# Token transformer with product-key experts: three steps earlier in their engines' orders, six product places, one-hots in halves

## The edit

Five edits, all in the expert layer. `final` of the half before runs in the middle of `top_pairs`. ScalarE takes the first gelu of the next block after four product parts instead of eight. The first similarity half stands before the last two down pieces, on TensorE and ScalarE. The ring has six places, two of them in a new tile. The two one-hot operations with the weights are made in two halves of 32 pairs, with a semaphore step each, and TensorE waits for the half that it reads.

```diff
--- before.py
+++ after.py
@@ -34,10 +34,10 @@
 GB = 2
 GT = GB * P
 NBLK = TOKENS // GT
-FOLD_AT, SIM_AT, TURN_FIRST, GATE = 7, 14, 7, 8
+FOLD_AT, SIM_AT, TURN_FIRST, GATE, LAST_SIM = 7, 14, 7, 8, 14
 SHIFT, GROUP = 4, 4
 GROUPS = EB // GROUP
-RING = 4
+RING, RING_MORE = 6, 2
 AHEAD = 8
 BQ = EB // 2
 PAIRS = P // 2
@@ -166,7 +166,7 @@
         up_parts = carve(EB, 2, DIM, dt=F16)
         feat_parts = [carve(2, DC * GT, dt=F16)]
         res_row = [carve(DIM)]
-        ring = carve(RING, 512)
+        ring_first = carve(RING - RING_MORE, 512)
         assert at[0] <= acts_at
         at[0] = acts_at
         acts = carve(2, EB, GT)
@@ -248,6 +248,12 @@
         at_a, at_b, wt_hi = turned[:, 0], turned[:, 1], turned[:, 2]
         wt_lo = sb("wt_lo", [P, PAIRS, 2], F16)
 
+
+        ring_more = sb("ring_more", [P, RING_MORE, 512])
+        ring = [ring_first[:, k, :] for k in range(RING - RING_MORE)] + [ring_more[:, k, :] for k in range(RING_MORE)]
+
+        def ring_slot(i, r, ch):
+            return ring[((2 * i + r) * 8 + ch) % RING].rearrange("p (b t) -> p b t", t=16)
 
         up_store = nc.dram_tensor("up_parts_dram", (P, EB, 2, DIM), F16, kind="Internal").ap()
 
@@ -533,7 +539,7 @@
                     pool.wait_ge(s_hi, (2 * i + r) * 8 + ch + 1)
                     at = r * P + ch % 2 * PAIRS + ch // 2 * UNIT
                     pool.tensor_tensor(act_parts[:, par, :, at:at + 16, 1],
-                                       ring[:, ch % RING, :].rearrange("p (b t) -> p b t", t=16),
+                                       ring_slot(i, r, ch),
                                        act_parts[:, par, :, at:at + 16, 0], ALU.subtract).then_inc(s_lo, 1)
 
             def block_rests(i, par):
@@ -624,9 +630,9 @@
                                          ps[p0:p0 + PAIRS, 6, 2 * P + p0:2 * P + p0 + PAIRS],
                                          ACT.Copy).then_inc(s_b6, 1)
 
-            def copy_sims(T, used):
-
-                for n in range(2):
+            def copy_sims(T, used, first=0, end=2):
+
+                for n in range(first, end):
                     act.wait_ge(s_sim, 2 * T + n + 1)
                     if used and n == 0:
                         act.wait_ge(s_simsf, T - 1)
@@ -686,9 +692,10 @@
                 product_parts(i, par, 0, 4, 8)
                 if i + 1 < NBLK:
                     copy_sims(2 * i + 3, True)
-                product_parts(i, par, 1, 0, 8)
+                product_parts(i, par, 1, 0, 4)
                 if i and i + 1 < NBLK:
                     gelus(i + 1, other, 0, 1)
+                product_parts(i, par, 1, 4, 8)
                 if i + 2 < NBLK:
                     split_features(feat_parts[par], par, 16 * (i // 2 + 2))
                 if i and i + 1 < NBLK:
@@ -696,9 +703,13 @@
                 if i + 1 < NBLK:
                     copy_turned(2 * i + 2)
                 if i and i + 1 < NBLK:
-                    gelus(i + 1, other, GATE, BQ)
+                    gelus(i + 1, other, GATE, LAST_SIM)
                 if i + 2 < NBLK:
-                    copy_sims(2 * i + 4, True)
+                    copy_sims(2 * i + 4, True, 0, 1)
+                if i and i + 1 < NBLK:
+                    gelus(i + 1, other, LAST_SIM, BQ)
+                if i + 2 < NBLK:
+                    copy_sims(2 * i + 4, True, 1, 2)
 
             for i in range(NBLK):
                 block_of_two(i, i % 2)
@@ -913,8 +924,8 @@
 
             def spread(i, r, u):
 
-                if u == 0:
-                    pe.wait_ge(s_oh, 2 * i + r + 1)
+                if u % 2 == 0:
+                    pe.wait_ge(s_oh, 2 * (2 * i + r) + u // 2 + 1)
                 pe.wait_ge(s_gf, (2 * i + r) * 8 + 2 * u + 2)
                 for p in range(UNIT):
                     tt = u * UNIT + p
@@ -994,9 +1005,12 @@
                         down(i + 1, feat_parts[other], 1, GATE)
                     turn_picks(i + 1, 0, 4 * i + 8)
                     if i:
-                        down(i + 1, feat_parts[other], GATE, BQ)
+                        down(i + 1, feat_parts[other], GATE, LAST_SIM)
                 if i + 2 < NBLK:
                     sim(i + 2, par, 0, 0)
+                if i and more:
+                    down(i + 1, feat_parts[other], LAST_SIM, BQ)
+                if i + 2 < NBLK:
                     sim(i + 2, par, 0, 1)
 
             for i in range(NBLK):
@@ -1217,7 +1231,7 @@
                 V.tensor_scalar(top_f[:, 0:HEADS, :], top_i[:, 0:HEADS, :], 2.0, None, ALU.mult)
                 V.tensor_copy(top_f[:, HEADS:PH, :], top_i[:, HEADS:PH, :])
 
-            def top_pairs(par, lk):
+            def top_pairs(par, lk, between=None):
 
                 picked, picked4, picked2 = picked_2[par], picked4_2[par], picked2_2[par]
 
@@ -1227,6 +1241,8 @@
                 take_wait().then_inc(s_ex, 1)
                 for h in range(HEADS):
                     ins = V.max_index(pick[:, h, :], score[:, h, :], pair_sums[:, h, :])
+                if between is not None:
+                    final(*between)
                 lk(ins)
 
                 flat = pick[:, :, :].rearrange("p h k -> p (h k)").unsqueeze(2).to_broadcast([P, PICKS, 2])
@@ -1293,8 +1309,11 @@
                 b_hi, b_lo = pairwise(hot_b_hi), pairwise(hot_b_lo)
                 lk(V.tensor_tensor(b_lo, places_row(EB), of_pick(at_b, EB), ALU.is_equal))
                 V.tensor_tensor(pairwise(hot_a), places_row(EA), of_pick(at_a, EA), ALU.is_equal)
-                lk(V.tensor_tensor(b_hi, b_lo, of_pick(wt_hi, EB), ALU.mult))
-                V.tensor_tensor(b_lo, b_lo, of_pick(wt_lo[:, :, :], EB), ALU.mult).then_inc(s_oh, 1)
+                wt_2, wt_2lo = of_pick(wt_hi, EB), of_pick(wt_lo[:, :, :], EB)
+                for p0 in range(0, PAIRS, PAIRS // 2):
+                    half = slice(p0, p0 + PAIRS // 2)
+                    lk(V.tensor_tensor(b_hi[:, half], b_lo[:, half], wt_2[:, half], ALU.mult))
+                    V.tensor_tensor(b_lo[:, half], b_lo[:, half], wt_2lo[:, half], ALU.mult).then_inc(s_oh, 1)
 
             def products(i, par, r):
 
@@ -1303,7 +1322,7 @@
                     dve.wait_ge(s_g, (2 * i + r) * 8 + ch + 1)
                     dve.wait_ge(s_lo, (2 * i + r) * 8 + ch + 1)
                     at = r * P + ch % 2 * PAIRS + ch // 2 * UNIT
-                    V.scalar_tensor_tensor(out=ring[:, ch % RING, :].rearrange("p (b t) -> p b t", t=16),
+                    V.scalar_tensor_tensor(out=ring_slot(i, r, ch),
                                            in0=acts[:, par, :, at:at + 16], scalar=prod_scale[:, 0:1],
                                            in1=ps[:, 2 + ch % 4, :].rearrange("p (t b) -> p b t", b=EB),
                                            op0=ALU.mult, op1=ALU.mult).then_inc(s_gf, 1)
@@ -1333,9 +1352,9 @@
                 products(i, par, 0)
                 if more:
                     top_keys(T + 2, lk)
-                    top_pairs(0, lk)
+                    top_pairs(0, lk, (i - 1, 1) if i else None)
                     experts(0, lk)
-                if i:
+                elif i:
                     final(i - 1, 1)
                 hots(T + 1, lk)
 
```

## The program it belongs to

```python
q = jnp.einsum('bnd,de->bne', x, w_q)                       # then normalized over all tokens
sim = jnp.einsum('pbnhd,hkpd->pbnhk', q, keys)              # 8 heads, 64 keys, 2 sides
sx, ix = jax.lax.top_k(sim[0], TOPK)
sy, iy = jax.lax.top_k(sim[1], TOPK)
all_scores = (sx[..., :, None] + sy[..., None, :]).reshape(b, n, H, TOPK * TOPK)
scores, pk = jax.lax.top_k(all_scores, TOPK)
indices = jnp.take_along_axis(all_indices, pk, axis=-1)     # of 4096 experts
h = gelu_new(jnp.einsum('bnd,bnhkd->bnhk', x, down_embed[indices]))
h = jax.nn.softmax(scores, axis=-1) * h
out = jnp.einsum('bnhk,bnhkd->bnd', h, up_embed[indices])
```

## The kernel as it stood

| | before |
|---|---|
| time, median of 3 runs | 957.92 us (956.54 to 959.19) |
| profiled execution | 956.57 us, span 954.7 us |
| granted TensorE clock, mean | 0.957 |
| busy: PE / DVE / ACT / POOL | 87% / 72% / 34% / 45% |
| VectorE product (L1306) | 745 ns each, x144 |
| VectorE waits for GpSimd before products, from 460 us on | 21.7 us in 48 waits |
| ScalarE: product part, gelu, sim copy (L654, L645, L633) | 780, 686, 597 ns each |
| ScalarE feature split (L639), one at 674.61 us | 0.62 us |
| GpSimd second part (L535) | 1338 ns each, x144 |
| VectorE one-hots times weights (L1296, L1297) | 1.22 and 1.22 us |

### Its profile

How to read it: one execution, slowest core, us unless ns; L and a number is a source line. 1 busy time by engine, 2 the same in 40 slices (tenths; PEclk the granted TensorE clock), 3 DMA queues, 4 the chain that set the end, 5 groups by cost and what they waited for, 6 DMA issues and landing times.

```text
span 954.7 us, 23194 instructions
## 1 busy us (share of the span) xinstructions
PE 833.8 (87%) x9504; PEld 651.3 (68%) x9504; DVE 687.2 (72%) x2361; ACT 327.2 (34%) x549; POOL 429.2 (45%) x247
## 2 busy tenths in 40 slices
PE   7989999999997996449898898898898888988868
PEld 5657788567786584326776776776776766767757
DVE  2766746686744677899689778887987977887951
ACT  0342320442222353212451550640642532533521
POOL 0123121042211317757456665754845765575532
PEclk9999999999999898768999999999999999999979
DMA  9900128200011300000000000000000000000000
GB/s 347 385 1 1 49 105 329 100 0 16 33 51 67 128 7 1 2 13 10 15 13 23 3 13 23 3 13 24 13 2 24 12 2 24 12 8 8 14 13 12
DMA packets 14258, 45.85 MB, mean 48 GB/s; under 512 B 1872, under 2 KB 10704, under 8 KB 12624
## 3 DMA queue, kind: packets, MB, share of 16 engines
q1 hardware_dynamic: 13152, 44.05, 12.1%
q10 hardware_dynamic: 1008, 0.42, 0.2%
HBM read 33.19 MB, written 11.27 MB: 47 GB/s over the span
## 4 chain that ended last, share of the span: by engine, by line
PE 55%; DVE 23%; POOL 10%; issue 8%; ACT 4%; DVEq 0%; POOLq 0%; ACTq 0%
PE ps L826 15%; PE ps L937 13%; PE ps L774 10%; POOL arena L535 8%; PE ps L792 7%; DVE top_i L1214 3%; DVE arena L1306 3%; DVE arena L1295 2%; DVE top_v L1207 2%; PE ps L900 2%; ACT arena L654 2%; DVE pick L1229 2%; PE ps L924 2%; PE ps L753 2%; PE ps L855 1%
## 5 line engine op out<-in xcount | busy, mean ns | idle before, releaser
L535 POOL TENSOR_TENSOR arena<-arena 128x512 f16<-128x512 f32 x144 | 186.5, 1338 | 170.4 <-ACT arena L654 170.4
L937 PE MATMUL ps<-arena 128*128 128x256 f16 x1728 | 211.6, 284 | 23.0 <-DVE arena L1315 21.7
L937 PEld LDWEIGHTS ps<-arena 128*128 128x128 f16 x1728 | 171.9, 102 | 59.7 <-issue 33.8
L826 PE MATMUL ps<-arena 128*128 128x256 f16 x1728 | 196.7, 273 | 17.3 <-ACT arena L645 17.2
L826 PEld LDWEIGHTS ps<-arena 128*128 128x128 f16 x1728 | 166.1, 98 | 40.2 <-ACT arena L645 19.2
L654 ACT ACTIVATE arena<-arena 128x512 f16<-128x512 f32 x144 | 104.4, 780 | 196.1 <-DVE arena L1306 195.6
L520 POOL TENSOR_TENSOR exps<-row_exp,exps_in 128x56 f32<-128x56 f32 x18 | 167.0, 9275 | 1.4
L1306 DVE SCALAR_TENSOR_TENSOR arena<-arena,prod_scale,ps 128x512 f32<-128x512 f32 x144 | 102.7, 745 | 88.6 <-PE ps L924 46.0
L645 ACT ACTIVATE arena<-ps,act_scale 128x512 f32<-128x512 f32 x144 | 98.6, 686 | 88.8 <-PE ps L826 88.6
L774 PE MATMUL ps<-arena 128*128 128x384 f32 x336 | 111.4, 487 | 4.4 <-ACT arena L588 4.4
L463 POOL TENSOR_TENSOR rstd<-var_eps,neg_half 128x3 f32<-128x3 f32 x24 | 20.5, 854 | 183.9 <-DVE var_eps L1043 183.9
(11 more groups left out here) (137 smaller groups left out, 887.2 us busy)
## 6 DMA issues: line engine op xcount, KB each, us to landing
arena<-in_patches SPq DMA_DIRECT2D x4, 1152.0 KB, 13.9
arena<-in_up SPq DMA_DIRECT2D x1, 4096.0 KB, 28.3
up_parts_dram<-arena SPq DMA_DIRECT2D x1, 4096.0 KB, 12.0
arena<-in_down SPq DMA_DIRECT2D x1, 4096.0 KB, 12.8
arena<-up_parts_dram SPq DMA_DIRECT2D x1, 4096.0 KB, 12.1
arena<-in_patches SPq DMA_DIRECT2D x6, 384.0 KB, 15.6
resid_dram<-arena SPq DMA_DIRECT2D x6, 384.0 KB, 2.3
feat_dram<-arena SPq DMA_DIRECT2D x6, 384.0 KB, 2.8
```

Of the source, the lines that this page charges most:

```text
L535: pool.tensor_tensor(act_parts[:, par, :, at:at + 16, 1], ring[:, ch % RING, :].rearrange("p (b t) -> p b t", t=16), act_parts[:, par, :, ...
L826: ins = nc.tensor.matmul(ps[:, q % 2, b * GT:(b + 1) * GT], down_parts[:, 2 * q + b, w, c * EA:(c + 1) * EA], parts[:, x, c * GT:(c + 1) * ...
L937: ins = nc.tensor.matmul(ps[:, 7, r * DIM:(r + 1) * DIM], act_parts[:, par, b, r * P:(r + 1) * P, x], up_parts[:, b, w, :], start=(b == 0 ...
```

## Measured

New time over old: 0.946, so faster.

The kernel after takes 906.59 us (median of 4 runs, 903.34 to 910.16) against 958.52 us before: a ratio of 0.946, 95% interval 0.942 to 0.950. That is 52 us less; 34 were forecast. The profiled execution took 903.34 us, with a span of 901.5 us, against 954.7; it is the fastest of the four, so differences between its trace and others can be some us larger than those of the times.

What follows compares the result with a forecast made beforehand. TensorE was taken to set the pace in the stage of nine blocks. Savings of 21 + 5 + 5.5 + 1.7 + 2.4 = 36 us, less a little for new waits, made 34: 924 us predicted, 915 to 935.

Steps and rivals of the forecast that it cites:

- the final sum: Put ahead of VectorE's index work, it ends TensorE's whole wait of about 3.1 us in seven blocks: 21 us.
- the first gelu: Moved up on ScalarE, TensorE's wait mostly moves to the second gelu: 0.9 us a block in six blocks, 5 us.
- the similarity half: Two pieces of down products on TensorE now cover the similarity copy: its 5.5 us of waits gone.
- the six product places: VectorE's waits for GpSimd end; slack in regular blocks, 1.7 us before the last block, where VectorE's chain sets the time.
- the one-hots in halves: TensorE starts 1.2 us sooner, on the path only at the last block's two long waits: 2.4 us.

## Afterwards

### Why the prediction was too small

**What it said and where it failed.** The prediction summed TensorE's waits: 21 us for the final sum, 5 for the first gelu, 5.5 for the similarity half, 1.7 for the six product places and 2.4 for the one-hots in halves, 36 us in all, rounded down to 34. The kernel became 52 us faster (958.5 to 906.6; 53.2 us between the profiled spans). The direction and the three waits of the regular blocks were about right. The step that failed is the price of the waits, above all "the whole wait of about 3.1 us falls away in seven blocks: 21 us": each was taken to cost as long as it lasts, and the slower products behind it were put at nothing without a reason. The runs show 1.67 us of clock loss behind each of the seven, 11.7 us, the largest part of the 18 us missed. A second term was too small, the six product places (1.7 us forecast, about 7 measured).

**The main cause: waits gone from TensorE's path, and the clock loss behind one of them.** From 400 us on, the wait for the final sum fell from 21.7 to 0.7 us, that for the first gelu from 17.2 to 11.2, that for the similarity copy from 5.5 to 0.8: 31.7 us against the 31.5 forecast. On top of it, in the kernel before, the 96 up products behind each of the seven waits for the final sum took 12.31 us, at a granted clock of 0.50 (the 1.2 GHz level) for part of it, and they take 10.64 us after. Seven times 1.67 us is 11.7 us, and it was there to be read: 96 up products at the end of the trace before took 10.64 us:

```profile
941.30 10.64 PE L937 MATMUL ps<-arena 128*128 128x256 f16 x96 [0.67 <-DVE arena L1315]
```

The forecast priced the wait and overlooked the duration of what came behind it.

Runs on the chip bear this out. With extra products of no use filling both the wait for the final sum and that for the first gelu, and every order as before, the kernel was 12.8 us faster (ratio 0.987), and every group behind them ran at full speed. Here the Trainium skill's page "TensorE: Matmul & The Clock Gate", Part 1 on the HAM clock gate, says that "the default state is throttled, and activity releases the throttle". The traces agree: in the seven blocks the level of 0.50 follows idle stretches, and with extra products in both of them it doesn't come.

**Taking away the wait for the final sum alone doesn't give the clock back whole.** With the wait for the final sum filled and that for the gelu left, the kernel gained only 3 us: the 96 products took 10.65 us, but the 72 down products behind the gelu's wait (2.5 to 3.3 us) now took 9.70 us in place of 8.03, in all seven blocks. With the final sum moved alone the kernel took 933.8 us, by the ratio 23.5 less than before (23.3 between the spans), and the terms read from the trace make 23.1: 21.0 of wait and 11.7 of clock gained, 6.3 of clock lost again behind the gelus, and 3.3 in longer waits for gelus and one-hots. In the kernel after, the gelu's waits are 1.2 to 1.7 us long and no group behind them is slow. What would come of shortening the gelu's wait alone wasn't run.

**The six places were undersized, and in part put down to the gelu.** "In regular blocks that is slack", the prediction said of the places, and gave them 1.7 us before the last block. Back at four places, the kernel after is 7 us slower by the ratios (9.1 between the spans: 3.7 around the first block, 2.8 at the end, and 2.6 in the middle, of which 1.67 are one clock loss). The prediction overlooked the first block, where TensorE waits for VectorE as in the last one: its wait for one-hots at 394.56 us was 6.2 us long, is 5.1 with all of the change but the places, and 3.0 after. In the middle, the places act through ScalarE. VectorE's waits for GpSimd before products, 23.1 us in 51 from 400 us on, are gone (back at four places they make 23.5 us in 51). Before, they spread out ScalarE's product parts, the last four of which each started after 0.3 to 0.5 us of waiting for VectorE, and the gelu stood behind the last:

```profile
673.42 0.77 ACT L654 ACTIVATE arena<-arena 128x512 f16<-128x512 f32 x1 [0.47 <-DVE arena L1306]
674.05 0.67 ACT L645 ACTIVATE arena<-ps,act_scale 128x512 f32<-128x512 f32 x1
```

With six places and the gelu behind all eight parts, the last four take 3.1 us in place of 4.5, with one wait of 0.19. TensorE's waits for the gelu, in us (7 each):

| | gelu behind eight parts | gelu behind four parts |
|---|---|---|
| four places | 17.2 (before), 18.3 (with the final sum moved) | 12.4 |
| six places | 7.2 | 11.2 |

Between the two columns of the lower row, and between the two kernels of the right column, nothing else differs; the kernels of the upper left field also lack the similarity and one-hot edits. So the move of the gelu hurts with six places, which is shown. With four it seems to help, near the 5 us that the forecast gave it, which isn't shown alone. With it undone, the kernel after took 902.1 us (ratio 0.941, 0.939 to 0.943, against 0.946, 0.942 to 0.950): 4.0 us less in the six middle blocks of the traces. That the gelu's waits fell by 6.0 us in all, where 5 were forecast, is luck: the forecast had the move alone, and the places and the move together gave less than the places without it (10.0 us, 17.2 to 7.2). The forecast had the mechanism of the move right (TensorE's wait goes to the next piece, forecast 1.9 us, measured 1.73), but not that the places would have done better without it.

**The halves of the one-hots.** Forecast 2.4 us, from the two long waits of the last block, and these fell by 2.4 (2.40 to 1.12 and 8.77 to 7.70 us). With whole operations the three waits for one-hots make 17.2 us in place of 14.1, and the time can't be told from the kernel after (908.0 us; ratios 0.948 and 0.946 with overlapping intervals). With the final sum moved alone, six short waits for one-hots appeared in the middle blocks; in the kernel after there are none. Which of the places and the halves covers them isn't told apart: the kernel after has none either with four places or with whole one-hots.

**The account.** Between the two spans: final sum 21.0, clock 11.7, gelu 6.0, similarity copy 4.7, one-hots 2.9 and picks 1.3 from 400 us on, the one-hots' wait at 394.56 us 3.2: 50.8 of 53.2 us. Most of the other 2.4 us is an eighth clock loss: behind a wait of 2.40 us in the last block, the kernel before has the level of 0.50 for some 3.4 us from 902.3 us on, about 1.7 us by an estimate (half of it: 3.4 us at 0.50 cost the group of 96 behind the final sum 1.67), and the kernel after, with a wait of 1.12 us there, has none:

```profile
903.00:904.00 1.00, 1.00 (x6) 0.50 0.00 0
904.00:905.00 1.00, 1.00 (x65) 0.50 0.00 0
```

The similarity copy's 4.7 us are read from the waits alone; that edit wasn't run by itself.

### What to carry to other kernels

Price an idle stretch of TensorE by the wait and by the group behind it: compare that group's duration with the same group elsewhere in the trace, and look at the granted clock in slices of 1 to 2 us. If a loop has two waits, removing one may only hand the clock loss to the other; extra products in both waits show cheaply what the clock is worth. And when a change bundles a deeper ring with a reordering made for the shallow one, try the ring without the reordering.

### What the runs showed of the hardware

- Idle stretches of the same length were not followed by the same clock. In the kernel before, seven waits of 2.34 to 3.54 us for the final sum all led to 0.50, while the gelu's waits of 2.2 to 2.8 us, about 20 us after each of them, never did. With the first of them gone, seven of seven (filled) or four of seven (final sum moved) of the gelu's waits did. In one trace 2.13 us did and 2.12 us did not, and in another 1.28 us did, with 0.44 and 0.34 us of idle time shortly before it. What decides isn't shown.
- Behind nearly all of these waits of 1.3 to 3.5 us the level falls when the work has begun again: the row of the wait itself shows 1.00, and 0.50 comes up to 1.3 us into the products. In the kernel with the final sum moved alone it fell some 0.7 us before the products once, in the wait that ends at 790.89 us. In the long waits it falls in the gap: in the one of 8.77 us in the kernel before, 919 to 920 us shows 0.66 and 920 to 925 us shows 0.50, with TensorE idle throughout.
- The loss is nearly the same each time: 1.67 us, be it a group of 96 (12.31 for 10.64), of 72 (9.70 for 8.03) or of 60 (8.39 for 6.72); two groups of 72 lost 1.6 and 1.3 us (9.65 and 9.34). The 1.3 us are those of the level that fell before the products, so that part of it passed while TensorE was idle.
- The four runs of the kernel after spread by 7 us (903.34, 905.08, 908.10, 910.16) along with the mean granted clock (0.972, 0.970, 0.964, 0.964). Only the first of them has a trace, so the stretches that differ aren't known.
